# Choice of experts and token sort moved from VectorE to GpSimd, scatter transfers one group later

### Which function is being tuned?

```
x = x + _L1_attn_ref(_layernorm(x), ...)          # 16 heads, 2048 x 2048 scores, softmax
x = x + _L1_ffn_ref(_layernorm(x), W1, b1, W2, b2)

def _L1_ffn_ref(x, W1, b1, W2, b2):
    x_flat = x.reshape(-1, d)
    h = jnp.mod(x_flat[:, :2].sum(axis=1).astype(jnp.int32), 8)
    sel = jnp.stack([h, jnp.mod(h + 1, 8)], axis=1)
    def step(acc, params):
        e, W1e, b1e, W2e, b2e = params
        w = jnp.any(sel == e, axis=1).astype(x.dtype) / 2
        y = jnp.maximum(x_flat @ W1e + b1e, 0.0) @ W2e + b2e
        return (acc + w[:, None] * y, None)
```

### What does the change do?

GpSimd chooses the experts of chunks 0 to 2 and sorts their tokens; VectorE keeps the choice for chunk 3. GpSimd has no reductions along a row here, so sums are made by adding halves, and the running sum over experts by three shifted additions: a choice has 15 dependent instructions in place of VectorE's 7, the sort 23 in place of 12. The sort stands at step 2 of group 13 in one piece (before: one instruction a step in steps 18 to 30 of group 12). The scatters stand in group 14, steps 0 to 22, one in two steps (before: in group 13, steps 4 to 26), and each now also waits until the exponentials of its step are about to be taken (`e_free`), where before it waited for nothing of the steps. In the diff, `sorting` on VectorE is removed whole, and the buffers get one row more.

```diff
                 p["gates"](q, maxs.take())
             elif q == 2:
                 p["ranks"](maxs.take())
-        elif G == 11 and 18 <= h < 31:
+        elif G == 12 and h == 2:
             p["places"]()
-        elif G == 12 and h % 2 == 0 and 4 <= h < 28:
-            p["scatter"](h // 2 - 2)
+        elif G == 13 and h % 2 == 0 and h < 22:
+            p["scatter"](h // 2)
+        elif G == 13 and h == 22:
+            p["scatter"](11)
 
     for _ in range(LEAD_MAXIMA - AHEAD):
...
+            ckp = sa("ckp", [128, 4, 32])[:, :, :]
+            svp = sa("svp", [128, 4, 4])
-            one8 = sa("one8", [128, 8])[:, :]
-            nb = sa("nb", [128, 4, 8])
+            nb = sa("nb", [128, 5, 8])
-            cb = sa("cb", [128, BLOCKS, 7])[:, :, :]
+            cb = sa("cb", [128, BLOCKS, 8])[:, :, :]
-        PLACED, CHOSEN = 10, 12
+        PLACED, CHOSEN = 18, 23
-        SORT_TABLES = 58 + BLOCKS
+        SORT_TABLES = 57 + BLOCKS
...
 
             def gates(q, m):
                 to = take_max(m)
-                w.wait_ge(S("h_gate"), 5)
+                w.wait_ge(S("h_gate"), 2)
                 for b in range(4):
                     t = e.transpose(to[0:8, 0, 128 * b:128 * b + 128], Gh[:, b, :], ident[:, :])
                 t.then_inc(S("m_full"), 1)
             def ranks(m):
 
                 to = take_max(m)[:, 0, 0:8 * SORTED_TOKENS + 8]
-                w.wait_ge(S("h_gate"), 3)
+                w.wait_ge(S("one_hot"), 3)
                 w.wait_ge(S("tabled"), SORT_TABLES)
                 e.matmul(to, below, OH.rearrange("p b x -> p (b x)"), start=True, stop=False)
...
 
             def choose(q):
 
-                n = 6 * q
+                if q < 3:
+                    return
+                n = 0
                 s_, tr, a_, b_ = (sv[:, i, :] for i in range(4))
-                xn = xnA[:, 4 * q:4 * q + 4, :] if q < 3 else xn4[:, :, :]
+                xn = xn4[:, :, :]
                 w.wait_ge(S("h_xn"), 4 * q + 4)
                 w.wait_ge(S("tabled"), 52)
                 e.tensor_tensor(s_, xn[:, :, 0], xn[:, :, 1], ALU.add).then_inc(S("h_cnt"), 1)
                 e.scalar_tensor_tensor(out=tr, in0=b_, scalar=-8.0, in1=a_, op0=ALU.mult, op1=ALU.add).then_inc(
                     S("h_cnt"), 1)
                 w.wait_ge(S("h_cnt"), n + 6)
-                if q < 3:
-                    e.tensor_tensor(OH[:, 4 * q:4 * q + 4, :], eA[:, 0, :, :], tr.unsqueeze(2).to_broadcast([128, 4, 8]),
-                                    ALU.is_equal).then_inc(S("h_gate"), 1)
-                    return
                 e.tensor_tensor(G2[:, :, :, :], eA[:, :, :, :],
                                 tr.unsqueeze(1).unsqueeze(3).to_broadcast([128, 2, 4, 8]), ALU.is_equal).then_inc(
                     S("h_gate"), 1)
-                w.wait_ge(S("h_gate"), 4)
+                w.wait_ge(S("h_gate"), 1)
                 e.tensor_tensor(Gh[:, :, :], G2[:, 0, :, :], G2[:, 1, :, :], ALU.add).then_inc(S("h_gate"), 1)
-
-            def ranks(m):
-                slot["rank"] = m
-
-            def sorting():
-
-                done = S("place")
-                n1_, n2_, incl, base = (nb[:, i, :] for i in range(4))
-                w.wait_ge(*freed(slot["rank"]))
-                w.wait_ge(S("tabled"), SORT_TABLES)
-                e.tensor_scalar(n1_, RK[:, SORTED_TOKENS, :], 1.0 / 128, 0.498, ALU.mult, ALU.add).then_inc(done, 1)
-                yield
-                w.wait_ge(done, 1)
-                e.tensor_scalar(n2_, n1_, 12582912.0, None, ALU.add).then_inc(done, 1)
-                yield
-                w.wait_ge(done, 2)
-                e.tensor_scalar(n1_, n2_, 12582912.0, None, ALU.subtract).then_inc(done, 1)
-                yield
-                w.wait_ge(done, 3)
-                e.tensor_tensor_scan(out=incl, data0=one8, data1=n1_, initial=0.0, op0=ALU.mult, op1=ALU.add).then_inc(
-                    done, 1)
-                yield
-                w.wait_ge(done, 4)
-                e.tensor_tensor(base, incl, n1_, ALU.subtract).then_inc(done, 1)
-                yield
-                w.wait_ge(done, 5)
-                e.scalar_tensor_tensor(out=RO, in0=base.unsqueeze(1).to_broadcast([128, SORTED_TOKENS, 8]), scalar=128.0,
-                                       in1=RK[:, 0:SORTED_TOKENS, :], op0=ALU.mult, op1=ALU.add).then_inc(done, 1)
-                yield
-                w.wait_ge(done, 6)
-                e.tensor_tensor(RO, RO, OH[:, 0:SORTED_TOKENS, :], ALU.mult).then_inc(done, 1)
-                yield
-                w.wait_ge(done, 7)
-                e.tensor_reduce(place, RO, AX.X, ALU.add).then_inc(done, 1)
-                yield
-                e.tensor_tensor(cb, bks.unsqueeze(2).to_broadcast([128, BLOCKS, 7]),
-                                incl[:, 0:7].unsqueeze(1).to_broadcast([128, BLOCKS, 7]), ALU.is_ge).then_inc(done, 1)
-                yield
-                w.wait_ge(done, 8)
-                e.tensor_copy(placeI, place).then_inc(done, 1)
-                yield
-                w.wait_ge(done, 9)
-                e.tensor_reduce(chosen, cb, AX.X, ALU.add).then_inc(done, 1)
-                yield
-                w.wait_ge(done, 11)
-                e.tensor_copy(chosenI, chosen).then_inc(done, 1)
-                yield
-
-            places = sorting()
 
             def column(i, m):
                 n = min(4, BLOCKS - 4 * i)
...
                     e.tensor_scalar(xn[:, b, :], x_tok[:, 4 * q + b, :], mv[:, 4 * q + b, 0:1],
                                     rstd[:, 4 * q + b:4 * q + b + 1], ALU.subtract, ALU.mult).then_inc(S("h_xn"), 1)
 
+            def choose(q):
+
+                if q == 3:
+                    return
+                n, done = 14 * q, S("p_cnt")
+                s_, tr, a_, b_ = (svp[:, i, :] for i in range(4))
+                xn, first = xnA[:, 4 * q:4 * q + 4, :], ckp[:, :, 0:4]
+                w.wait_ge(S("h_xn"), 4 * q + 4)
+                w.wait_ge(S("tabled"), 52)
+                e.tensor_tensor(s_, xn[:, :, 0], xn[:, :, 1], ALU.add).then_inc(done, 1)
+                w.wait_ge(done, n + 1)
+                e.tensor_tensor(ckp, s_.unsqueeze(2).to_broadcast([128, 4, 32]), kk[:, :, 0:32], ALU.subtract).then_inc(
+                    done, 1)
+                w.wait_ge(done, n + 2)
+                e.tensor_scalar(ckp, ckp, 0.0, None, ALU.is_ge).then_inc(done, 1)
+                for i, half in enumerate((16, 8, 4, 2)):
+                    w.wait_ge(done, n + 3 + i)
+                    e.tensor_tensor(ckp[:, :, 0:half], ckp[:, :, 0:half], ckp[:, :, half:2 * half], ALU.add).then_inc(
+                        done, 1)
+                w.wait_ge(done, n + 7)
+                e.tensor_tensor(a_, ckp[:, :, 0], ckp[:, :, 1], ALU.add).then_inc(done, 1)
+                w.wait_ge(done, n + 8)
+                e.tensor_tensor(first, a_.unsqueeze(2).to_broadcast([128, 4, 4]), kk[:, :, 32:36],
+                                ALU.subtract).then_inc(done, 1)
+                w.wait_ge(done, n + 9)
+                e.tensor_scalar(first, first, 0.0, -8.0, ALU.is_ge, ALU.mult).then_inc(done, 1)
+                w.wait_ge(done, n + 10)
+                e.tensor_tensor(ckp[:, :, 0:2], ckp[:, :, 0:2], ckp[:, :, 2:4], ALU.add).then_inc(done, 1)
+                w.wait_ge(done, n + 11)
+                e.tensor_tensor(b_, ckp[:, :, 0], ckp[:, :, 1], ALU.add).then_inc(done, 1)
+                w.wait_ge(done, n + 12)
+                e.tensor_tensor(tr, b_, a_, ALU.add).then_inc(done, 1)
+                w.wait_ge(done, n + 13)
+                e.tensor_tensor(ckp[:, :, 0:8], eA[:, 0, :, :], tr.unsqueeze(2).to_broadcast([128, 4, 8]),
+                                ALU.subtract).then_inc(done, 1)
+                w.wait_ge(done, n + 14)
+                e.tensor_scalar(OH[:, 4 * q:4 * q + 4, :], ckp[:, :, 0:8], 0.0, None, ALU.is_equal).then_inc(
+                    S("one_hot"), 1)
+
+            def ranks(m):
+                slot["rank"] = m
+
+            def places():
+
+                done = S("place")
+                held, odd, even, incl, base = (nb[:, i, :] for i in range(5))
+                w.wait_ge(*freed(slot["rank"]))
+                w.wait_ge(S("tabled"), SORT_TABLES)
+                w.wait_ge(S("one_hot"), 3)
+                e.tensor_scalar(held, RK[:, SORTED_TOKENS, :], 1.0 / 128, 0.498, ALU.mult, ALU.add).then_inc(done, 1)
+                w.wait_ge(done, 1)
+                e.tensor_scalar(odd, held, 12582912.0, None, ALU.add).then_inc(done, 1)
+                w.wait_ge(done, 2)
+                e.tensor_scalar(held, odd, 12582912.0, None, ALU.subtract).then_inc(done, 1)
+                for i, (step, src, dst) in enumerate(((1, held, odd), (2, odd, even), (4, even, incl))):
+                    w.wait_ge(done, 3 + 2 * i)
+                    e.tensor_copy(dst[:, 0:step], src[:, 0:step]).then_inc(done, 1)
```

(40 more changed lines are left out.)

### What does the profiler show before the change?

The page is one execution under the profiler, slowest core; times in us unless marked ns, Lnnn a source line. Parts: engine busy times, 40 slices in busy tenths (PEclk is TensorE's granted clock), DMA queues, the critical chain, the costliest instruction groups (busy, mean ns, idle before and its releaser), DMA issues.

```text
span 1518.4 us, 22689 instructions
## 1 busy us (share of the span) xinstructions
PE 1311.4 (86%) x8452; PEld 511.9 (34%) x8452; DVE 1211.0 (80%) x1442; ACT 1056.3 (70%) x1836; POOL 665.5 (44%) x649
## 2 busy tenths in 40 slices
PE   4644789879968978886499999999999998999998
PEld 2211334334443433332122222222222222236963
DVE  3999889978988962675799999999999997933522
ACT  5542588688827725462199998999899987997653
POOL 1888869868977956563222113111111113111340
PEclk8767889989988998997689999999999998999999
DMA  8222222213312201421103111100010000010210
GB/s 234 89 75 72 71 77 97 77 51 91 109 52 82 94 24 36 96 46 35 44 27 54 30 30 41 23 2 2 2 23 3 2 2 20 5 30 12 74 33 28
DMA packets 65249, 75.72 MB, mean 50 GB/s; under 512 B 8649, under 2 KB 41290, under 8 KB 65010
## 3 DMA queue, kind: packets, MB, share of 16 engines
q1 hardware_dynamic: 64370, 72.70, 17.0%
q0 software_dynamic: 768, 1.57, 0.3%
HBM read 66.04 MB, written 8.21 MB: 49 GB/s over the span
## 4 chain that ended last, share of the span: by engine, by line
PE 50%; DVE 20%; POOL 10%; issue 9%; ACT 7%; SPq 2%; DMA 1%; another core or an unknown queue 0%; POOLq 0%; DVEq 0%; ACTq 0%
DVE mx L1714 16%; PE PS L987 12%; PE PS L975 6%; PE PS L752 5%; PE PS L743 5%; PE PS L944 4%; POOL D L1965 3%; PE PS L1059 2%; PE PS L1074 2%; PE PS L695 2%; POOL D L1984 2%; PE PS L1095 2%; PE PS L1083 2%; PE PS L661 1%; PE PS L831 1%
## 5 line engine op out<-in xcount | busy, mean ns | idle before, releaser
L1352 ACT ACTIVATE aa<-PS 128x512 f32<-128x512 f32 x1024 | 551.7, 597 | 63.4 <-PE PS L975 52.0
L1714 DVE TENSOR_REDUCE mx<-PS 128x2 f32<-128x1024 f32 x480 | 552.8, 1216 | 16.3 <-PE PS L944 8.0
L987 PE MATMUL PS<-aa,D 128*32 128x256 f32 x4096 | 323.0, 393 | 1.5 <-ACT aa L1352 0.6
L975 PE MATMUL PS<-D 54*128 54x512 bf16 x1024 | 213.2, 391 | 13.4 <-ACT aa L1352 11.7
L2086 POOL CAST n<-nm 4x512 bf16<-4x512 f32 x15 | 9.1, 604 | 453.5 <-ACT nm L1334 453.5
L944 PE MATMUL PS<-D 51*128 51x512 bf16 x960 | 191.3, 386 | 18.3 <-DVE mx L1714 17.8
L752 PE MATMUL PS<-xnT,f_w 128*128 128x512 f32 x288 | 159.2, 647 | 7.1 <-ACT HB L1242 6.4
L1486 DVE TENSOR_TENSOR_SCAN PS<-PS,D 128x512 f32<-128x512 f32 x128 | 157.5, 1231 | 7.6
L1242 ACT ACTIVATE HB<-PS 128x512 f32<-128x512 f32 x144 | 84.0, 595 | 105.6 <-PE PS L752 98.2
L743 PE MATMUL PS<-HB,f_w 128*128 128x512 f32 x288 | 144.8, 612 | 6.1 <-DVE GO L1581 5.9
L987 PEld LDWEIGHTS PS<-aa,D 128*32 128x32 f32 x4096 | 84.3, 108 | 192.9 <-issue 153.9
(11 more groups left out here) (341 smaller groups left out, 1712.4 us busy)
## 6 DMA issues: line engine op xcount, KB each, us to landing
D<-bc SPq DMA_DIRECT2D x128, 256.0 KB, 3.5
GB<-gd SPq DMA_DIRECT2D x32, 256.0 KB, 3.7
D<-sc SPq DMA_DIRECT2D x72, 64.0 KB
aa<-in_L_ffn_W SPq DMA_DIRECT2D x9, 256.0 KB, 3.1
D<-in_L_ffn_W SPq DMA_DIRECT2D x9, 256.0 KB, 3.4
f_w<-in_L_ffn_experts_w SPq DMA_DIRECT2D x1, 2048.0 KB, 9.3
f_w<-in_L_ffn_experts_w SPq DMA_DIRECT2D x8, 256.0 KB, 5.7
aa<-gh SPq DMA_DIRECT2D x1, 2048.0 KB, 7.0
```

What stands on the lines that cost most here:

```text
L975: e.matmul(take_exp(s + hh), KS[64 * hh:64 * hh + 54, p, 128 * kb:128 * kb + 128], QP[64 * hh:64 * hh + 54, qc % 2, p, :], start=True, sto ...
L987: t = e.matmul(PS[32 * j:32 * j + 32, 7, cs], va[:, kb, 9 * h:9 * h + 32], Pt[K % 3][:, 512 * j + 256 * n:512 * j + 256 * n + 256], start= ...
L1352: e.activation(Pt[K % 3][:, c:c + 512], bank((s + hh) % 3), ACT.Exp).then_inc(S("e_free"), 1)
L1714: e.tensor_reduce(mx4[:, G % 2, b, 2 * pair:2 * pair + 2, c:c + 1], max_banks(m), AX.X, ALU.max).then_inc(freed(m)[0], 1)
```

### How fast was the old version?

| | |
|---|---|
| time, median of 3 runs | 1510.88 us (1507.57, 1510.88, 1517.38) |
| profiled execution: its own time, its span | 1520.13 us, 1518.4 us |
| PE busy (TensorE) | 1311.4 us, 86% |
| DVE busy (VectorE) | 1211.0 us, 80% |
| ACT busy (ScalarE) | 1056.3 us, 70% |
| POOL busy (GpSimd) | 665.5 us, 44% |
| row maxima, L1714 | 480 of 1216 ns, 552.8 us busy |
| exponentials, L1352 | 1024 of 597 ns, 551.7 us busy |

### Did it help?

The kernel needs nearly the same time, 0.34% less.

The changed kernel takes 1506.35 us (median of 16 runs, 1503.97 to 1510.15) against 1511.51 us before (16 runs, 1506.77 to 1517.38): a ratio of 0.9966 with a 95% interval of 0.9953 to 0.9978, so 5.2 us less (3.3 to 7.1). Its profiled execution took 1506.3 us, with a span of 1504.6 us. The profiled execution of before took 1520.13 us, 8.6 us above the median of its kernel, and so the two spans differ by 13.8 us: more than the two kernels do.

What follows compares the result with a forecast made beforehand. The prediction took VectorE to bound the steps where the change acts. It summed 6.2 us of relief + 3 for transfers - 0.5 for a wait to about 9 us less, 1502 us, range 1494 to 1510.

Steps and rivals of the forecast that it cites:

- Where VectorE bounds, an instruction between two row maxima is on the path: Attention steps with a choice: the path runs through VectorE, and choosing experts delays the next maximum by 1.56 us for seven instructions.
- Relief from three choices: Three choices of experts removed from VectorE's path between row maxima: 3 x 1.56 = 4.7 us less.
- Relief from the sort: Twelve sort instructions removed from VectorE: 2.7 us at a choice instruction's cost, taken as 1.5 us since tucked between maxima.
- a wait of at most 1 us on GpSimd's slower choice: Ranks on TensorE come 4.7 us after a choice estimated at 4 to 5 us: at worst 1 us, once; 0.5 subtracted.
- 3 us from spreading the transfers: Group with back-to-back scatters, 47.4 us against 37.8: some 8.5 us lost; one transfer in two steps counted as 3 us gained.

### Why the prediction held, and where its terms were off

The time fell by 5.2 us (1511.51 to 1506.35; interval 3.3 to 7.1), and the main cause is the work taken off VectorE. The traces show 3.3 us of it: from the first to the last group of the attention the changed kernel takes 540.17 us, and the kernel before 543.46 in an execution without a standstill.

No gain was seen from the transfers where VectorE keeps the work. With only the transfers moved and spaced the kernel took 1511.3 us (ratio 0.9996), and with each transfer made twice 1511.05 us. With each choice worked out three times on VectorE it took 1529.9 us.

With the choice and the sort on GpSimd, the whole change took 1506.35 us. With the transfers back in the earlier group, but spaced, the kernel took 1505.82 us. In the later group, but back to back, it took 1506.83 us. Earlier and back to back, as before, it took 1509.75 us. All 52 runs of those four have a mean of 1507.5 us, and the 36 runs of three kernels that keep the work on VectorE 1511.0 us: 3.5 us less.

The kernel of 1509.75 us is the one that only moves the work, and by its 12 runs alone no gain is shown (1.8 us, from 5.3 less to 0.6 more). Much of its excess goes with the granted clock. Its six runs with a mean granted clock below 0.928 took 1510.9 to 1513.7 us, its six others 1505.6 to 1508.7. Over the runs at 0.928 or more alone, the four kernels with the work on GpSimd have medians of 1505.2 to 1506.2 us, and those that keep it on VectorE, without the extra choices, 1509.4 to 1510.7. The bound of 0.928 is drawn from these same runs, and the clock may itself depend on what the transfers do.

The steps of the prediction, one by one:

- *Where VectorE bounds, an instruction between two row maxima is on the path.* Right. Before, VectorE's maxima had 92.7% of the chain of waits in those steps, and the choice nearly all the rest. (TensorE has twelve instructions in a step there, eight products, two scores and two for the maxima; the prediction wrote six calls, and nothing in its sum hangs on it.)
- *Relief from three choices, 4.7 us.* Right in kind, a fifth too large. A group with a choice went from 41.81 to 40.52 us, 1.29 us less and not 1.56, so three are 3.9 us. In the kernel after, the chain there runs through TensorE's products and scores (VectorE's maxima have 18.4% of it), so the last quarter of a microsecond seems not to be VectorE's to give; no run tests this.
- *Relief from the sort, 1.5 us, less 0.5 for a wait of at most 1 us on GpSimd's slower choice.* Together right, 1.0 us forecast and about 1.0 measured. The group behind the third choice gave 1.18 us (38.99 to 37.81). The third choice's own group gave 1.07 us, 0.22 less than the two others, although the start of the sort had left it: TensorE's ranks waited for GpSimd (1.19 us of idle time before their weight load), and that took back a little more than the start of the sort gave. The choice took 5.1 us where 4 to 5 were estimated.
- *3 us from spreading the transfers.* This step failed. The 8.4 us of standstill and low clock in the profiled execution of before were taken for a habit of the kernel. A second trace of the unchanged kernel has the same transfers back to back and VectorE busy 4.97 of 5 us, at full clock, and that group lasts 38.99 us. The profiled execution's own time, 8.6 us above the median, was a warning that its lost stretch might not be in the ordinary run; the prediction used this to shrink the term and kept it. What spacing may be worth with the work on GpSimd is told below.
- *No term for anything else.* There should have been one. In each of the four traces with the work on GpSimd, one group is 1.5 us longer: the one that the whole change shows lasts 39.35 us in place of 37.81, with a granted clock of 0.69 in a 5 us stretch of it, behind 5 us in which TensorE worked 4.41. Full speed is 1.00, and the stretch of low clock in the profiled execution of before shows 0.50; 0.69 reads as a mixture of the two. A pair of scores that takes 0.39 us behind that stretch takes 0.61 in it. None of the three traces that keep the work on VectorE, and have neither the standstill nor extra choices, has such a stretch. The Trainium skill, TensorE: Matmul & The Clock Gate, Part 1, lists two states of this clock, 1.2 and 2.4 GHz. The windows shown here agree: the lowest of them is 0.50 of full speed.

So the trace of the whole change has 1.29 + 1.29 + 1.07 + 1.18 - 1.54 = 3.3 us less than the second trace of before. By the traces the forecast of 9 us was too large by 3 us for the transfers, 0.8 for the choices and 1.5 for the clock. The measured 5.2 lies nearer to it than the 3.3 of the groups, by 1.9 us that no term of the sum explains: that part is luck.

What stays open. The groups account for 3.3 us of the 5.2, and the other 1.9 are within the interval (3.3 to 7.1). The stretch ahead of the first group, in which nothing was changed, ended between 784.7 and 793.8 us in the nine traces, a spread wide enough for that. It ended at 784.7 to 786.6 in the four with the work on GpSimd and at 787.4 to 793.8 in the other five; no run tells chance from a cause there.

Nor is it settled what spaced transfers are worth. With the sort on GpSimd the 28 spaced runs have a mean of 1506.6 us and the 24 others 1508.7 us, 2.1 us more (about 0.5 to 3.7), over two chips. With the sort on VectorE it is 1511.7 us spaced and 1510.5 us as before, the other way and inside the spread. Spacing that pays only with the sort on GpSimd, or only in rare executions, is thus not excluded. One of six traces with back-to-back transfers has a standstill, none of three with spaced ones. What the engines waited for in it is not known: the profile says "remote". Why the clock falls once in each relieved kernel, and beside ten transfers in the kernel with each choice made three times (1.5 us there too), was not tried.

### What carries over to other kernels?

Take a second trace before costing a striking stretch of the first, and compare the profiled execution's own time with the median: here they were 8.6 us apart, and the most striking stretch of the page, 8.4 us long, was an event of that execution. When work leaves the engine that bounds a stage, expect less than its own time back, here 1.29 of 1.56 us. And give what a slower engine now makes more distance to its reader: four steps of 1.18 us were just too few for a choice of 5.1 us.

### What the hardware did that was not expected

- Twenty transfers back to back from GpSimd, 64 KB each and 1.27 us apart, beside three loaded engines, did not lengthen their group (38.99 us with none, with ten or with twenty), at a DMA share of 0.16 to 0.17.
- Standing time of TensorE was paid beyond its own length: 2.9 us more on VectorE made the group 4.3 us longer, as TensorE worked 1.71 of 5 us and the granted clock fell to 0.66 behind it.
- Small dependent instructions cost only a little more on GpSimd: the 128x4 sum that opens a choice took 0.20 us on GpSimd and 0.15 on VectorE, the 128x128 comparison's first step 0.40 and 0.29. The choice took 5.1 against 1.56 us because it is 15 instructions in place of 7, and they start on average 0.35 us apart on GpSimd and 0.24 on VectorE. The Trainium skill, GPSIMD Engine Reference, section 3.1, has GpSimd 1.96 times slower for a sum with 2048 elements in a row; at these sizes the traces show 1.3 to 1.4 times.
